# A four-stage decoder kernel: per-head outputs scaled after the product, denser first-stage streams, one shift moved to GpSimd

### Which function is being tuned?

```python
# layer 0, attention: 16 heads of 64, rotary positions, causal
q, k = apply_rope(q), apply_rope(k)
attn = softmax(where(causal, neg, einsum('bhid,bhjd->bhij', q, k) * scale))
out = relu(merge(attn @ v) @ W_o1) @ W_o2          # then normed, times gamma
# layer 0, cross attention: one head of 128 over ctx_1024
# layer 0, ffn: 16 experts, top 2, capacity 320; plus 2 shared experts
# layer 1, attention: 16 heads of 8, pairwise rotary positions, causal, inside a pre-norm block
a = softmax(where(causal, einsum('bhqd,bhkd->bhqk', q, k) / sqrt(8), -inf))
x = x + merge(einsum('bhqk,bhkd->bqhd', a, v)) @ Wo
x = x + gelu(layernorm(x) @ W1 + b1) @ W2 + b2
# layer 1, cross attention: 16 heads of 8, a bias from equal ids added to the scores
scores = einsum('bihd,bjhd->bhij', Q, K) * SCALE + B_struct[:, None]
out = einsum('bhij,bjhd->bihd', softmax(scores), V).reshape(Bsz, Sq, D) @ Wo.T + bo
# layer 1, ffn: 64 experts of 32, top 8, dense; plus 2 shared experts of 256
```

### Which lines change?

In the second stage both attentions turn the exponentials as they come; the product of a head has 64 queries by 9 columns, the ninth being a one, so that it gives the row's sum; VectorE takes the reciprocals and scales the 8 columns, and TensorE turns the result. The row sums and the two scalings on GpSimd go, and self attention's shift moves from VectorE to GpSimd. In the first stage the scaling of probabilities moves from VectorE to GpSimd, the two halves of the rotary product become one instruction with a reversed view, and the keys and values of the cross attention are made in the gate's bank in two buffers. `normed` uses another instruction in both stages. The order and lags of all lists are new. In the middle the second group of ids is loaded earlier, into a buffer of its own, and the casts are split.

```diff
@@ -384,7 +385,7 @@
 
 
 AHEAD = 3
-STRIDE = 40
+STRIDE = 9
 
...
@@ -429,7 +430,7 @@
 
 def normed(dve, b, run, dst, src, rstd_ready):
     dve.wait_ge(rstd_ready, run.n)
-    return dve.tensor_scalar(dst, src, b.mv[:, 0:1], b.rstd, ALU.subtract, ALU.mult)
+    return dve.scalar_tensor_tensor(dst, src, b.mv[:, 0:1], b.rstd.to_broadcast([P, D]), ALU.subtract, ALU.mult)
 
 
...
@@ -488,7 +489,8 @@
     q.s = [c(1024) for _ in range(2)]
     p.pT, p.oT, p.o1T = c(1024), c(1024), c(D)
     p.x1 = [c(D) for _ in range(AHEAD)]
-    b.cT, b.x1T, b.qk, b.vB, b.pBT = c(D), c(D), c(2 * D), c(D), c(D)
+    b.cT, b.x1T, b.q, b.pBT = c(D), c(D), c(D), c(D)
+    b.k, b.vB = [c(D) for _ in range(2)], [c(D) for _ in range(2)]
     g.x2T = c(D)
     for x in (p, b):
...
-    def p_rstd_b(P_):
-        rstd(pool, k, p, P_, s.var_b, s.rstd_b)
+    def p_scaled(P_):
+        pool.wait_ge(s.rsum_done, P_.n)
+        scaled(pool, p, q.s[P_.lane], s)
+
+    def n_rstd_a(N_):
+        rstd(pool, k, p, N_, s.var_a, s.rstd_a)
+
+    def n_rstd_b(N_):
+        rstd(pool, k, p, N_, s.var_b, s.rstd_b)
 
     def c_rstd(C_):
         rstd(pool, k, b, C_, s.var_c, s.rstd_c)
 
-    if at[4]: c_rstd(at[4])
+    if at[6]: c_rstd(at[6])
+    if at[3]: n_rstd_a(at[3])
+    if at[2]: p_scaled(at[2])
     if at[0]: q_rotated(at[0], 0)
     if at[0]: q_rotated(at[0], 1)
+    if at[3]: n_rstd_b(at[3])
     if at[0]: q_rotated(at[0], 2)
-    if at[2]: p_rstd_a(at[2])
-    if at[2]: p_rstd_b(at[2])
     if at[0]: q_rotated(at[0], 3)
 
...
         if Q_.u:
-            pe.wait_ge(s.qkT_done, 4 * Q_.u)
+            pe.wait_ge(s.qkT_done, 4 * Q_.u - 1)
         pe.transpose(q.bank[1][:, 0:P], Q_.tile(k.x_all), k.ident).then_inc(s.xT_ps, 1)
 
     def q_queries_keys(Q_, c):
         if not c:
             pe.wait_ge(s.xT_done, Q_.n)
+        if c == 1 and Q_.u:
+            pe.wait_ge(s.qkT_done, 4 * Q_.u)
         if c > 1 and Q_.u:
             pe.wait_ge(s.masked, 2 * Q_.u + c - 3)
         pe.matmul(q.bank[QK_BANKS[c]][:, :], q.xT, k.w_qkv0[:, c * 512:(c + 1) * 512],
...
 
-    def q_scores(Q_):
-
-
-
-        pe.wait_ge(s.qkT_done, 4 * Q_.n)
+    def r_scores(R_):
+
+
+
+        pe.wait_ge(s.qkT_done, 4 * R_.n)
         for m in range(PAIRS):
             for seq in range(2):
...
+
+    def c_turned(C_):
         if C_.u:
             pe.wait_ge(s.var_c, C_.u)
-        pe.transpose(b.bank[:, 0:P], C_.tile(k.ctx_all[:, :]), k.ident).then_inc(s.cT_ps, 1)
-
-    def c_keys_values(C_):
-        pe.wait_ge(s.cT_done, C_.n)
-        pe.matmul(b.bank[:, P:2 * P], k.wk0, b.cT, start=True, stop=True)
-        pe.matmul(b.bank[:, 0:P], b.cT, k.wv0, start=True, stop=False)
-        pe.matmul(b.bank[:, 0:P], k.ones[0:1, :], k.bv0, start=False, stop=True).then_inc(s.kv_ps, 1)
-
-    def c_turned(C_):
-        pe.wait_ge(s.kv_done, C_.n)
         pe.wait_ge(s.x1_done, C_.n)
         pe.transpose(b.bank[:, 0:P], p.x1[C_.turn], k.ident).then_inc(s.x1T_ps, 1)
...
@@ -626,9 +638,10 @@
 
     def c_scores(C_):
         pe.wait_ge(s.q_done, C_.n)
+        pe.wait_ge(s.kv_done, C_.n)
         for seq in range(2):
             w = slice(seq * SEQ, (seq + 1) * SEQ)
-            mm = pe.matmul(b.bank[w, 0:SEQ], b.qk[:, w], b.qk[:, P + w.start:P + w.stop], start=True, stop=True)
+            mm = pe.matmul(b.bank[w, 0:SEQ], b.q[:, w], b.k[C_.lane][:, w], start=True, stop=True)
         mm.then_inc(s.sB_ps, 1)
 
     def c_turn(C_):
@@ -637,9 +650,11 @@
 
     def c_outputs(C_):
         pe.wait_ge(s.pBT_done, C_.n)
-        pe.matmul(b.bank[:, 0:P], b.pBT, b.vB, start=True, stop=True).then_inc(s.cB_ps, 1)
+        pe.matmul(b.bank[:, 0:P], b.pBT, b.vB[C_.lane], start=True, stop=True).then_inc(s.cB_ps, 1)
 
     def g_turned(G_):
+
+        pe.wait_ge(s.kv_done, min(G_.n + 2, TILES))
         pe.wait_ge(s.x2_done, G_.n)
         if G_.u:
             pe.wait_ge(gs.ngate_done, G_.u)
...
-    if at[14]: c_outputs(at[14])
-    if at[11]: q_values(at[11], 1)
-    if at[11]: q_turned_back(at[11], 1)
-    if at[13]: c_context(at[13])
-    if at[11]: q_turned_back(at[11], 2)
-    if at[11]: q_turned_back(at[11], 3)
-    if at[13]: c_keys_values(at[13])
-    if at[11]: q_scores(at[11])
-    if at[10]: q_turned(at[10])
-    if at[14]: g_turned(at[14])
-    if at[13]: c_turned(at[13])
-    if at[10]: q_queries_keys(at[10], 0)
-    if at[13]: c_queries(at[13])
-    if at[10]: q_queries_keys(at[10], 1)
-    if at[13]: c_scores(at[13])
-    if at[12]: p_turn(at[12], 0)
-    if at[12]: p_turn(at[12], 1)
-    if at[10]: q_queries_keys(at[10], 2)
-    if at[12]: p_outputs(at[12])
-    if at[10]: q_queries_keys(at[10], 3)
-    if at[12]: p_first(at[12])
-    if at[13]: c_turn(at[13])
-    if at[12]: p_second(at[12])
-    if at[14]: g_logits(at[14])
-    if at[10]: q_values(at[10], 0)
-    if at[10]: q_turned_back(at[10], 0)
+    if at[6]: q_turned_back(at[6], 3)
+    if at[10]: c_queries(at[10])
+    if at[9]: k_keys_values(at[9])
+    if at[5]: q_turned(at[5])
+    if at[10]: c_scores(at[10])
+    if at[6]: r_scores(at[6])
+    if at[11]: g_turned(at[11])
+    if at[5]: q_queries_keys(at[5], 0)
+    if at[7]: p_turn(at[7], 0)
+    if at[5]: q_queries_keys(at[5], 1)
+    if at[7]: p_turn(at[7], 1)
+    if at[5]: q_queries_keys(at[5], 2)
+    if at[11]: g_logits(at[11])
+    if at[10]: c_turn(at[10])
+    if at[7]: p_outputs(at[7])
+    if at[10]: c_outputs(at[10])
+    if at[5]: q_queries_keys(at[5], 3)
+    if at[5]: q_values(at[5], 0)
+    if at[7]: p_first(at[7])
+    if at[5]: q_turned_back(at[5], 0)
+    if at[7]: p_second(at[7])
+    if at[9]: c_turned(at[9])
+    if at[5]: q_values(at[5], 1)
+    if at[8]: k_context(at[8])
+    if at[5]: q_turned_back(at[5], 1)
+    if at[5]: q_turned_back(at[5], 2)
 
 
...
-        act.activation(b.vB, b.bank[:, 0:P], ACT.Copy).then_inc(s.kv_done, 1)
+    def k_context(K_):
+        act.wait_ge(s.cT_ps, K_.n)
+        act.activation(b.cT, g.bank[:, P:2 * P], ACT.Copy).then_inc(s.cT_done, 1)
+
+    def k_keys_values(K_):
+        if K_.u > 1:
+            act.wait_ge(s.cB_ps, K_.u - 1)
+        act.wait_ge(s.kv_ps, K_.n)
+        act.activation(b.k[K_.lane], g.bank[:, 2 * P:3 * P], ACT.Identity, bias=vec(k, "L0_xattn_b_k"))
+        act.activation(b.vB[K_.lane], g.bank[:, P:2 * P], ACT.Copy).then_inc(s.kv_done, 1)
 
     def c_turned(C_):
...
         dve.wait_ge(s.qk_ps, 4 * Q_.u + c + 1)
-        src = cut(q.bank[QK_BANKS[c]][:, :], HD0)
         w = slice(c * 512, (c + 1) * 512)
-        ra, rb, hh = cut(q.ra[:, w], HD0), cut(q.rb[:, w], HD0), HD0 // 2
-        dve.tensor_tensor(ra, src, over(k.cos0, 8), ALU.mult)
-        dve.tensor_tensor(rb[:, :, 0:hh], src[:, :, hh:], over(k.nsin0, 8), ALU.mult)
-        dve.tensor_tensor(rb[:, :, hh:], src[:, :, 0:hh], over(k.sin0, 8), ALU.mult).then_inc(s.rope_parts, 1)
-
-    def q_masked(Q_, seq):
-        if Q_.u > 1 and not seq:
-            dve.wait_ge(s.pT_ps, 2 * (Q_.u - 1))
-        dve.wait_ge(s.s_ps, Q_.n)
-        dst = q.s[Q_.lane].rearrange("p (m q j) -> p m q j", q=2, j=SEQ)[:, :, seq, :]
+        src, dst = [ap.rearrange("p (n f h) -> p n f h", f=2, h=HD0 // 2) for ap in (q.bank[QK_BANKS[c]][:, :], q.rb[:, w])]
+        signed = k.table[:, TABLE["nsin0"][0]:TABLE["sin0"][1]].rearrange("p (f h) -> p f h", f=2)
+        dve.tensor_tensor(cut(q.ra[:, w], HD0), cut(q.bank[QK_BANKS[c]][:, :], HD0), over(k.cos0, 8), ALU.mult)
+        dve.tensor_tensor(dst, src[:, :, ::-1, :], signed.unsqueeze(1).to_broadcast([P, 8, 2, HD0 // 2]), ALU.mult)\
+            .then_inc(s.rope_parts, 1)
+
+    def r_masked(R_, seq):
+        if R_.u > 1 and not seq:
+            dve.wait_ge(s.pT_ps, 2 * (R_.u - 1))
+        dve.wait_ge(s.s_ps, R_.n)
+        dst = q.s[R_.lane].rearrange("p (m q j) -> p m q j", q=2, j=SEQ)[:, :, seq, :]
         dve.scalar_tensor_tensor(dst, cut(q.bank[HALF_BANKS[seq]][:, :], SEQ), float(HD0) ** -0.5,
                                  over(k.causal[:, 0:SEQ], PAIRS), ALU.mult, ALU.add).then_inc(s.masked, 1)
 
@@ -797,25 +814,24 @@
         shift(dve, p, q.s[P_.lane], s)
 
     def p_sums(P_):
-        link(row_sum(dve, link, p, q.s[P_.lane], P_, s))
-
-    def p_scaled(P_):
-        scaled(dve, p, q.s[P_.lane], s)
-
-    def p_stats(P_):
-        dve.wait_ge(s.o2_ps, P_.n)
+        if P_.u:
...
-    if at[6]: c_residual(at[6])
-    if at[5]: p_normed(at[5])
-    if at[4]: p_shift(at[4])
-    if at[7]: g_top(at[7])
-    if at[6]: c_normed(at[6])
-    if at[4]: p_sums(at[4])
-    if at[4]: p_scaled(at[4])
-    if at[3]: q_masked(at[3], 0)
-    if at[7]: g_choice(at[7], 0)
-    if at[3]: q_masked(at[3], 1)
-    if at[7]: g_choice(at[7], 1)
-    if at[2]: q_rotate(at[2], 0)
-    if at[5]: c_max(at[5])
-    if at[2]: q_rotate(at[2], 1)
-    if at[2]: q_rotate(at[2], 2)
-    if at[5]: c_reciprocal(at[5])
-    if at[2]: q_rotate(at[2], 3)
-    if at[4]: p_stats(at[4])
-    if at[6]: g_logits(at[6])
-    if at[4]: p_residual(at[4])
+    if at[12]: c_max(at[12])
+    if at[14]: g_choice(at[14], 1)
```

(279 more changed lines are left out.)

107 lines of the change are left out of this document (44 added, 63 removed).

### What did one profiled run look like?

One profiled execution on the slowest core, in us unless ns is written; L12 is line 12 of the kernel. 1 busy time (PEld: TensorE's weight loads), 2 busy tenths in 40 slices (PEclk: granted clock), 3 DMA queues, 4 the chain that ended last, 5 costly groups with the idle time before them and its releaser, 6 DMA issues. The chain is left out here.

```text
span 1078.6 us, 22838 instructions
## 1 busy us (share of the span) xinstructions
...
## 2 busy tenths in 40 slices
...
GB/s 279 103 2 1 2 1 2 2 2 2 2 2 1 1 268 15 4 17 158 48 109 31 100 6 5 6 47 48 62 65 60 51 54 50 44 44 44 45 80 54
DMA packets 38688, 51.77 MB, mean 48 GB/s; under 512 B 5120, under 2 KB 30214, under 8 KB 36276
## 3 DMA queue, kind: packets, MB, share of 16 engines
...
q0 software_dynamic: 2048, 2.78, 1.6%
...
## 5 line engine op out<-in xcount | busy, mean ns | idle before, releaser
L427 POOL TENSOR_TENSOR work<-work,table 128x1 f32<-128x1 f32 x144 | 84.8, 590 | 218.2 <-DVE work L422 218.1
L513 POOL TENSOR_TENSOR work<-work 128x512 f32<-128x512 f32 x64 | 81.2, 1271 | 180.8 <-DVE work L784 180.8
L459 POOL TENSOR_TENSOR work<-work 128x1024 f32<-128x1024 f32 x32 | 60.5, 1894 | 82.8 <-DVE work L455 82.8
L473 ACT ACTIVATE work<-bank 128x512 f32<-128x512 f32 x96 | 53.8, 610 | 58.9 <-PE bank L467 58.9
L467 PE MATMUL bank<-ident,work 128*128 128x128 f32 x384 | 59.9, 307 | 30.2 <-POOL work L459 27.0
L1904 ACT ACTIVATE work<-bank,vec 128x128 f32<-128x128 f32 x256 | 73.4, 386 | 5.1 <-PE bank L1757 5.1
...
L1757 PE MATMUL bank<-work,early 128*128 128x128 f32 x512 | 70.9, 284 | 1.4 <-ACT work L1913 1.3
L1780 PE MATMUL bank<-early,work 128*128 128x128 f32 x512 | 69.6, 288 | 1.5 <-DVE work L2048 1.4
L546 PE MATMUL bank<-early,work 128*128 128x512 f32 x128 | 68.7, 629 | 2.4 <-ACT work L685 2.4
L467 PEld LDWEIGHTS bank<-ident,work 128*128 128x128 f32 x384 | 49.2, 158 | 36.4 <-POOL work L459 31.0
L1757 PEld LDWEIGHTS bank<-work,early 128*128 128x128 f32 x512 | 65.0, 199 | 3.5 <-ACT work L1913 3.1
...
...
## 6 DMA issues: line engine op xcount, KB each, us to landing
...
```

What stands on the lines that cost most here:

```text
L427: pool.tensor_tensor(b.rstd, b.ve, k.minus_half, ALU.pow).then_inc(rstd_ready, 1)
L459: eng.tensor_tensor(cut(s_, SEQ), cut(s_, SEQ), along(b.rsum, SEQ), ALU.mult).then_inc(sems.p_norm, 1)
L473: act.activation(b.pT[:, half * 512:(half + 1) * 512], banks[half][:, :], ACT.Copy).then_inc(sems.pT_done, 1)
L513: pool.tensor_tensor(q.ra[:, w], q.ra[:, w], q.rb[:, w], ALU.add).then_inc(s.roped, 1)
```

### How fast was the old version?

| | |
|---|---|
| time, median of 3 runs | 1079.92 us (1072.75 to 1088.82) |
| profiled execution: time, span | 1080.36 us, 1078.6 us |
| PE / DVE / ACT / POOL busy | 74% / 72% / 49% / 34% |
| mean granted TensorE clock | 0.896 |
| one round of the first stage (first masking, 212.48 to 231.50 us) | 19.0 us |
| one round of the second stage (a gating of the experts, 757.74 to 782.85 us) | 25.1 us |
| last gate product of the first stage | 375 us |
| first piece of the second stage's chain | 606 us |

### Did it help?

Faster: a run takes 4.1% less time than it did.

The kernel after takes 1037.38 us (median of 4 runs, 1034.43 to 1040.45), the kernel before 1082.89 us beside it. The ratio is 0.9589, with a 95% interval of 0.9507 to 0.9671, so it is 4.1% faster. The profiled execution spans 1035.7 us against 1078.6 us.

A forecast was written before the change was run, and what follows sets the result against it. VectorE was taken to bound both pipelined stages before, TensorE the second stage after. First stage 29 - 5, second stage 26 and middle 3 sum to 53 us, making 1080 into 1027 us, range 998 to 1056 us.

The forecast's parts named there:

- all three of its terms: First stage 29 us less 5 us in the emptying pipeline, second stage 26 us, split casts in the middle 3 us.
- forecast 20.3: Second stage: VectorE's work per tile falls by about 2.9 us to 20.3 us.
- That TensorE becomes the bound: Second stage: with two more transposes, 0.6 us, TensorE at 22.1 us per tile bounds the round instead of VectorE.
- The nine-column products: Second stage, TensorE: the 9-column products should cost no more than the 26.1 us of before.
- Rounds 1.7 us shorter forecast: Second stage: rounds fall from 25.1 to 23.4 us; 15 rounds by 1.7 us is 26 us.
- The stretched norm in the second stage: Second stage, VectorE: the norm into the output falls from 1.5 to 0.35 us.
- rounds of 17.1 us forecast: First stage: VectorE falls to about 15.7 us per tile, rounds from 19.0 to 17.1 us; 15 by 1.9 is 29 us.
- The norm's stretch: First stage, VectorE: the 957 ns norm loses its stretch with the other instruction, another 0.6 us per tile.
- the four rotary pairs: First stage, VectorE: four pairs of 0.42 us halves become one pass of about 0.69 us each, 0.6 us less per tile.
- The emptying, forecast to give back 5 us: First stage: a tile passes through about one and a half rounds more, losing some 5 us in the emptying pipeline.
- a gain of 3 us forecast: Middle: the split casts may give 3 us.
- The way to the other side: TensorE waits for GpSimd's shift, weight loads cost more: second-stage rounds 26 us, first stage's gain lost, about 1085 us; no separate chance.

### Why the prediction came out right, and which steps were wrong

The forecast was 1027 us, in a range of 998 to 1056 us, against 1037.4 us measured: a gain of 53 us forecast and 45.5 us measured. The total was near, but that is partly luck: all three of its terms were off, and an error of the other sign in the second stage made up for one of the other two. In the traces, whose spans differ by 42.9 us, the first stage gave 14.6 us (forecast 24), the middle took 7.6 us more (forecast: 3 less), and the second stage gave 35.9 us (forecast 26).

**What sets the second stage's round.** The kernel before was said to be bound by VectorE (93% busy), and the runs fit that. The main cause of the measured gain is the work taken off VectorE's list in the second stage, together with lists made for the new pieces: that stage fell from 485.2 to 449.3 us, and a steady round of it from 25.1 to 22.45 us, while VectorE's work in the round fell from 23.25 to 19.28 us (forecast 20.3). Parts put back into the kernel after show it. With self attention's shift back on VectorE, 1.23 us of work, the kernel took 1061.2 us, and its rounds at a full granted clock 23.71 us, 1.26 us more. With the two row sums and their reciprocals computed beside the new way it took 1087.7 us, and such rounds 25.15 us, 2.70 us more. In the whole kernel these are 24 and 50 us, which is more than the work itself, as other rounds of both kernels ran at a granted clock of 0.87 to 0.93 and were up to 3 us longer. Such prices do not add up to the gain. Scaling in the product's small result costs VectorE about 2.1 us per tile in return, read from the timeline (808.72 to 809.78 and 810.04 to 811.09 us), or 34 us for 16 tiles. And the lists matter as much as the work: with the new pieces put by hand into the second stage's lists of before, the kernel took 1148 us. How much the new order gives by itself stays open.

**That TensorE becomes the bound: wrong.** TensorE at 97% busy looked like it. With 1.16 us of its products per tile left out, rounds went from 22.45 to 22.3 us and the kernel stayed at 1037.1 us. VectorE, only 86% busy, still set the round at a full clock, one for one with the work put into its list. Its idle time is made of short waits, in the round from 799.48 us above all 1.0 us for TensorE's scores and 0.7 us for GpSimd's reciprocal root. No run took work off VectorE or touched ScalarE, which is 88% busy. The nine-column products did cost more than those of before (35.4 us of TensorE for 16 tiles, against 26.1 us for 15), also against the forecast; TensorE was busy for 21.89 us per round with them (forecast 22.1).

**Rounds 1.7 us shorter forecast: too small, and saved by luck.** A steady round fell by 2.66 us, since the bound was not TensorE. But the forecast multiplied its 1.7 us by 15 rounds, and not all 15 are steady. The mean over them fell from 24.56 to 22.88 us, so that they gave 25.3 us, close to the forecast 26: in the kernel after the first three distances between maskings still took 23.3 to 26.0 us, the last two of them at granted clocks of 0.50 and 0.57. The other 10.3 us came from the emptying of the second stage's pipeline (89.3 to 79.0 us), for which the forecast had no term; its cause was not tested.

**The stretched norm in the second stage: right in size, for the wrong reason.** The norm into the output took 1.5 us on average before and was forecast to fall to 0.35 us through the other instruction. It did fall, to 336 ns, but with the old instruction put back it stayed at 330 ns and the kernel took 1039.5 us. What took the stretch away is that GpSimd no longer scales 128 by 1024 elements twice per tile: in the kernel before, such a scaling runs for 1.89 us from 771.89 us and the norm, begun 0.05 us later, for 1.92 us. With two such multiplications put back, on data that nobody waits for and beside the row sums, the norm averaged 700 ns and the kernel became 12.1 us slower than with the sums alone. The Trainium skill's page "SBUF — State Buffer", section "Who interferes with whom", says that a VectorE instruction with two inputs in SBUF contends with a GpSimd instruction that reads SBUF, and that one with at most one such input outside the two-port modes does not. The trace agrees: a two-input residual of 0.35 us took 1.92 us beside GpSimd's 1.90 us scaling, while layer-norm statistics, with one input in SBUF, took their usual 0.29 us at 246.67 us, inside 2.50 us of GpSimd's rotary sums that began at 245.81. That section of the Trainium skill's page "SBUF — State Buffer" also lists the tensor-scalar among the operations that can enter a two-port mode and then contend. That agrees too: a comparison of 16 elements went from 0.23 to 1.83 us beside the same scaling.

**First stage: rounds of 17.1 us forecast, 19.2 measured.** This is the step that failed most. The forecast took the scaling off VectorE for nothing in return. The 1.23 us scaling did leave VectorE, but on GpSimd it runs for 1.90 us from just ahead of the residual, which lasts until it is over: 1918 ns instead of 352. The move costs VectorE 1.57 us to save 1.23. The norm's stretch was forecast to go with the other instruction; it stayed (1131 ns between 100 and 300 us, against 1026 there before, and 1073 with the old instruction put back). The second instruction of each of the four rotary pairs, with the reversed view, saved 0.06 us per pair, not 0.15: pairs start 1.19 us apart against 1.25 to 1.27 before, since the two short halves that it replaces, 416 ns each, overlapped and started only 0.33 us apart. Putting the row sums behind the residual only moved the wait to the next such instruction and gave 19.7 us rounds.

**What the first stage gained came from its filling.** It ends 14.6 us earlier (forecast: 24). From the second tile's masking on, three rounds take 14.2 to 14.6 us instead of 18.0 to 18.3, and the last masking comes at 313.95 instead of 326.62 us. On VectorE the cross attention's and the gate's pieces now lag by one or two rounds more behind the rotary products, so that the first rounds are without them. The emptying, forecast to give back 5 us, took 51.8 us against 53.7. This is read from the traces and the lists and was not tested.

**The middle: a gain of 3 us forecast, a loss of 7.6 measured.** The split casts were taken for a relief of ScalarE. The first of them now stands one expert after the issue of its load, so that ScalarE waits for that DMA, 4.1 us for one group of ids and 4.6 us for the next, and the experts behind it wait too. With the casts together again the kernel took 1028.5 us, 8.8 us less, and the middle 209.7 us instead of 220.6. That is 3.3 us less than the 213.0 us of before; it may be the early load of the second group of ids, which was not tested alone.

**The way to the other side.** A slower second stage through the longer path over GpSimd's shift did not happen with the lists as made. With the lists of before and the new pieces put in by hand it did get slower, with rounds of 30 us and 1148 us in all, and ScalarE's waits for GpSimd's shifts are among the longest there (26.4 us in the 200 us from 750 us).
